# Two-pair attention and expert kernel on eight cores: the attention's operand stacks built from SBUF to SBUF, with another slot order

**Profile.** The page is one execution under the profiler, slowest core; times in us unless marked ns, Lnnn a source line. Parts: engine busy times, 40 slices in busy tenths (PEclk is TensorE's granted clock), DMA queues, the critical chain, the costliest instruction groups (busy, mean ns, idle before and its releaser), DMA issues.

```text
span 639.0 us, 7481 instructions; the slowest of 8 cores (634.5 to 639.0 us)
## 1 busy us (share of the span) xinstructions
PE 469.8 (74%) x2536; PEld 292.3 (46%) x2536; DVE 404.1 (63%) x826; ACT 261.7 (41%) x556; POOL 159.8 (25%) x95
## 2 busy tenths in 40 slices
PE   2226793989759983799989895585655966789994
PEld 1113351655425552697547662221123513667773
DVE  2436702462046412655446889999888889889994
ACT  1500140335401650325666873555323243336664
POOL 0560200011000200101010535253542262224444
PEclk9757576798955996899996896786876888889998
DMA  8798383004910293000013233233331230000001
GB/s 230 195 122 149 79 115 36 4 3 88 121 15 4 62 125 39 2 2 3 2 21 117 71 79 95 70 95 124 92 90 66 65 85 0 0 2 0 2 2 33
DMA packets 22429, 39.93 MB, mean 62 GB/s; under 512 B 2588, under 2 KB 12084, under 8 KB 21684
## 3 DMA queue, kind: packets, MB, share of 16 engines
q1 hardware_dynamic: 22392, 39.46, 29.6%
HBM read 33.95 MB, written 5.51 MB: 62 GB/s over the span
## 4 chain that ended last, share of the span: by engine, by line
DVE 32%; PE 29%; DMA 17%; ACT 8%; issue 7%; SPq 4%; POOL 2%; DVEq 0%; POOLq 0%; ACTq 0%
DVE ps_wide L1109 11%; DMA sb_stack<-part_scratch 9%; DMA part_scratch<-sb_parts 7%; PE ps_wide L606 4%; PE ps_wide L602 3%; DVE sb_stack L1188 3%; ACT ps_am L1483 3%; DVE sb_stack L1196 2%; DVE sb_mx L943 2%; SPq L477 2%; DVE sb_stack L1202 2%; PE ps_am L648 2%; ACT ps_bb L1483 2%; PE ps_am L733 2%; DVE sb_stack L1119 1%
## 5 line engine op out<-in xcount | busy, mean ns | idle before, releaser
L943 DVE TENSOR_REDUCE sb_mx<-ps_wide 128x2 f32<-128x512 f32 (+1 forms) x96 | 63.6, 689 | 65.5 <-PE ps_wide L606 65.5
L777 PE MATMUL ps_wide<-sb_stack,sb_first 128*128 128x512 f32 x128 | 81.5, 747 | 28.4 <-DVE sb_stack L1119 27.8
L1626 POOL TENSOR_TENSOR sb_stack<-sb_stack 128x1024 f32<-128x1024 f32 x32 | 75.2, 2353 | 106.4 <-DVE ps_wide L1109 78.2
L1386 ACT ACTIVATE sb_tmp<-ps_wide 128x384 f32<-128x384 f32 x128 | 56.5, 488 | 55.1 <-PE ps_wide L633 54.8
L602 PE MATMUL ps_wide<-sb_masks 128*128 128x256 bf16 (+1 forms) x96 | 40.8, 425 | 44.1 <-DMA sb_stack<-part_scratch 36.8
L777 PEld LDWEIGHTS ps_wide<-sb_stack,sb_first 128*128 128x128 f32 x128 | 25.0, 227 | 75.0 <-DVE sb_stack L1119 66.5
L1593 POOL TENSOR_TENSOR sb_tmp<-sb_tmp,sb_stack 128x512 f32<-128x512 f32 x32 | 41.9, 1310 | 64.5 <-ACT sb_stack L1519 64.3
L1615 POOL TENSOR_TENSOR sb_rstd<-sb_ve,sb_minus_half 128x4 f32<-128x4 f32 (+1 forms) x10 | 12.7, 1267 | 172.6 <-DVE sb_ve L1223 164.7
L606 PE MATMUL ps_wide<-sb_stack 72*128 72x256 bf16 (+1 forms) x256 | 53.3, 331 | 0.0
L1483 ACT ACTIVATE ps_am<-sb_tmp,sb_rest 128x255 f32<-128x255 f32 x64 | 27.8, 467 | 42.2 <-DVE ps_wide L1109 42.2
L648 PE MATMUL ps_am<-sb_tmp,sb_turned 128*32 128x256 f32 x256 | 43.2, 407 | 0.3
(11 more groups left out here) (176 smaller groups left out, 995.5 us busy)
## 6 DMA issues: line engine op xcount, KB each, us to landing
sb_stack<-part_scratch SPq DMA_DIRECT2D x32, 256.0 KB
sb_stack<-bc_scratch SPq DMA_DIRECT2D x32, 256.0 KB, 3.9
part_scratch<-sb_parts SPq DMA_DIRECT2D x36, 128.0 KB, 2.4
sb_res<-bc_scratch SPq DMA_DIRECT2D x16, 256.0 KB, 3.3
sb_tmp<-bc_scratch SPq DMA_DIRECT2D x16, 256.0 KB, 3.4
sb_stack<-in_gate_up SPq DMA_DIRECT2D x2, 1024.0 KB, 16.7
sb_stack<-in_w SPq DMA_DIRECT2D x1, 1024.0 KB, 13.4
sb_stack<-part_scratch SPq DMA_DIRECT2D x8, 128.0 KB
```

The lines of the kernel that those rows point to most:

```text
L777: mm(my.wide.buf(("y", chunks[c][0])), ident[:, :], my.hsr.buf(use), start=False, stop=(use[1:] == (NCH - 1, 1)), skip_group_check=True).t ...
L943: V.tensor_reduce(my.mx[:, 2 * s + qt, h0:h0 + heads], my.wide.buf(use).rearrange("p (h k) -> p h k", k=n), AX.X, ALU.max, negate=True).th ...
L1386: A(my.pr.buf(use), my.wide.buf(use)[:, 0:PROB], ACT.Exp, scale=SCALE).then_inc(my.wide.sem_free(use), 1)
L1626: G(my.dbr.buf(use).rearrange("p (j d t) -> p j d t", j=2, d=ND), my.brow[:, c % ROW_BUFS, :, :].unsqueeze(2).to_broadcast([P, 2, ND, S]), ...
```

**Timings so far.**

| what | us |
|---|---|
| median of 3 runs (640.78 to 642.75) | 642.38 |
| the profiled execution | 640.75 |
| its span on the slowest core | 639.0 |
| busy: PE / DVE / ACT / POOL | 469.8 / 404.1 / 261.7 / 159.8 |
| from 0 to 256 us, busy: PE / DVE | 169.7 / 98.3 |
| from 384 to 640 us, busy: PE / DVE | 184.0 / 225.6 |
| chain that ended last: DMA / SP queue | 17% / 4% of the span |
| PE idle for the loads of the stacks | 36.8 |

**Computes.**

```python
score = jnp.einsum('bhqd,bhkd->bhqk', q, k) / math.sqrt(HEAD_DIM)
score = jnp.where(causal[None, None], score, -jnp.inf)
attn = jax.nn.softmax(score, axis=-1)
out = jnp.einsum('bhqk,bhkd->bhqd', attn, v)
```

**Change tried.** q and k are split into a high and a low float32r word each. Copies from SBUF to SBUF put them on three blocks of 32 rows: q as four groups of four heads, k once per head with zeros in the rows of the other heads, so that every product runs over 128 rows. Per attention these are 60 copies issued by SP, besides 8 or 4 that clear rows of q; per pair 8 more set rows of ones, and the k tile is zeroed once, by POOL for one pair and by DVE for the other. The maxima are transposed by TensorE straight onto rows 96 to 103 and put into the q stack by ACT and DVE, with no DMA. The pass for the maxima uses one product over 512 columns per bank, on four banks. Probabilities have seven buffers instead of four; the expert weights get tiles of their own and are loaded later; and the strings of the slot order are all new (one line of one of them is shown).

```diff
-NPART = 3
-KS = NPART * NPART * HD
 STRIP = 32
-KM = KS + 2
+KS, KM = 0, 1
+HG = H // 4
+TOP = 3 * STRIP
+BLOCKS = (((0, 1), (2,)), ((0, 2), (1,)))
+STACK_DMAS = (HG + H) * 3
+CLEARED = (16 * 2 * HG, 16 * 3 * HG)
...
+            slots += [("max", a, s, g) for g in range(3)] + [("turn_max", a, s)]
+        slots += [("attend", a, s, g) for s in range(NSEQ) for g in range(HG)]
...
+        for n, before in enumerate((("max", 0, 1, 1), ("max", 1, 0, 1), ("max", 1, 1, 1))):
+            slots.insert(slots.index(before), ("split", n))
...
     "sync": (
-        "0010100000000000111011000101100000000001111100110101000111001000001111111111000100000100000110110101"
+        "0001100100110000000110000010000111111010010011001100101001010111100111101111100111100100010011000000"
...
+        with nc.sbuf_tensor(f"sb{n}_k_masked", [P, 16 * T], F32R) as ks:
+            self.ks, self.ks_f = ks[:, :].rearrange("p (h t) -> p h t", t=T), ks[:, :].bitcast(F32)
...
+        self.highs, self.lows = ([mine, k_word] for mine, k_word in zip((self.yhh, self.yhl), self.k_words))
+        self.top_high = yh
+        self.ones = turned[:, T:2 * T]
...
-        self.pr = Ring([tmp[:, b * PROB:(b + 1) * PROB] for b in range(4)], sem, "pr", probs, quiet=probs)
+        self.pr = Stream([tile[:, b * PROB:(b + 1) * PROB] for tile, n in ((tmp, 5), (yh_f, 2)) for b in range(n)], sem, "pr", probs)
...
+    def max_line(self, j):
+        return (self.wide, self.wide, self.am, self.bb)[j]
...
+            def ones(my):
+                sp.wait_ge(*my.zeroed.at(1))
+                sp.wait_ge(*my.steps.at(1))
+                for row in range(2 * HG):
+                    at, j = TOP + row, row % 4
+                    sp.dma_start(my.ks_f[at:at + 1, :].rearrange("p (g j t) -> p g j t", g=HG, t=T)[:, :, j, :],
+                                 my.ones[at:at + 1, :].unsqueeze(1).to_broadcast([1, HG, T])).then_inc(my.ones_in.sem, 16)
+            def clear(my, a):
                 if a == 0:
+                    sp.wait_ge(*my.norm.at(NORM_X))
+                    sp.wait_ge(*my.xbias_ready.at(1))
+                else:
+                    for h in (H - 2, H - 1):
+                        sp.wait_ge(*my.wide.filled(("st", 0, NSEQ - 1, h)))
+                for to in (q.bitcast(F32) for q in my.qs):
+                    sp.dma_start(to[TOP:TOP + 8, :], my.ks_f[TOP + 8:TOP + 16, 0:T]).then_inc(my.cleared.sem, 16)
+                    if a == 0:
+                        sp.dma_start(to[TOP + 8:P, :], my.ks_f[TOP + 8:P, 0:T]).then_inc(my.cleared.sem, 16)
+            def stack(my, a):
+                clear(my, a)
+                for low in range(2):
+                    for k, which in enumerate("qk"):
+                        if not low:
+                            sp.wait_ge(*my.high_out.at(2 * a + k + 1))
+                        elif a == 0:
+                            sp.wait_ge(*my.low_out.at(k + 1))
+                        else:
+                            sp.wait_ge(*my.wide.released((which, 1)))
+                        word = (my.highs, my.lows)[low][k].bitcast(F32)
+                        for block in BLOCKS[k][low]:
+                            for g in range(HG if k == 0 else H):
+                                n = STRIP if k == 0 else HD
+                                to = my.qs[g].bitcast(F32) if k == 0 else my.ks_f[:, g * T:(g + 1) * T]
+                                at = block * STRIP + (0 if k == 0 else g % 4 * HD)
+                                sp.dma_start(to[at:at + n, :], word[g * n:(g + 1) * n, :]).then_inc(my.stacked.sem, 16)
...
+            def late_loads(my, a, s, g):
+                if my is pairs[0] and (a, s, g) == (0, 0, 0):
+                    load(LOAD_EXPERTS0, experts0_loaded)
+                if my is pairs[0] and (a, s, g) == (0, 1, 0):
+                    load(LOAD_EXPERTS1, experts1_loaded)
+                    load(LOAD_LATE, late_loaded)
...
             def max_pass(my, a, s, g):
+                if s == 0 and g == 0:
+                    pe.wait_ge(*my.stacked.at(16 * STACK_DMAS * (a + 1)))
+                    pe.wait_ge(*my.cleared.at(CLEARED[a]))
+                    pe.wait_ge(*my.ones_in.at(16 * 2 * HG))
+                qt, n = (1, S) if g < 2 else (0, P)
+                heads = T // n
+                for j in range(4):
+                    use, line = ("max", a, s, 4 * g + j), my.max_line(j)
+                    h0 = heads * (4 * g + j) if g < 2 else heads * j
+                    pe.wait_ge(*line.emptied(use))
+                    bank = line.buf(use).rearrange("p (h k) -> p h k", k=n)
                     mm(bank[:, :, n - P:n], identb, mask_qk.unsqueeze(1).to_broadcast([P, heads, P]),
                        start=True, stop=False, skip_group_check=True)
+                    mm(bank, my.qs[h0 // 4][:, s * S + qt * P:s * S + (qt + 1) * P], my.ks[:, h0:h0 + heads, s * S:s * S + n],
+                       start=False, stop=True, skip_group_check=True).then_inc(line.sem_full(use), 1)
...
+            def max_turn(my, a, s):
+                pe.wait_ge(*my.doubled.at(NSEQ * a + s + 1))
+                for half in range(2):
+                    use = ("mT", a, s, half)
+                    pe.wait_ge(*my.wide.emptied(use))
+                    for i in range(2):
+                        for t in range(2):
+                            last = mm(my.wide.buf(use)[TOP:TOP + 8, (2 * i + t) * P:(2 * i + t + 1) * P],
+                                      my.mx[:, 2 * s + t, 2 * half + i, :, :].rearrange("p b j -> p (b j)"), ident,
+                                      start=True, stop=True)
                     last.then_inc(my.wide.sem_full(use), 1)
...
             def scores(my, a, s, h):
...
-                mm(dst[:, 0:S], my.ks[0:KM, h, s0:s0 + P], my.qs[0:KM, h, s0:s0 + S],
+                mm(dst[:, 0:S], my.ks[:, h, s0:s0 + P], my.qs[g][:, s0:s0 + S],
                    start=False, stop=True, skip_group_check=True)
-                mm(dst[:, S:PROB], my.ks[0:KM, h, s0 + P:s0 + S], my.qs[0:KM, h, s0 + P:s0 + S],
+                mm(dst[:, S:PROB], my.ks[:, h, s0 + P:s0 + S], my.qs[g][:, s0 + P:s0 + S],
                    start=False, stop=True, skip_group_check=True).then_inc(my.wide.sem_full(use), 1)
...
+            def lows(my, a):
+                for k, (which, src) in enumerate((("q", my.qf), ("k", my.kf))):
+                    dve.wait_ge(*my.high_out.at(2 * a + k + 1))
                     if a == 0:
+                        V.tensor_tensor(my.lows[k], src, my.highs[k], ALU.subtract).then_inc(my.low_out.sem, 1)
                     else:
+                        V.tensor_tensor(my.lows[k], my.wide.buf((which, 1)), my.highs[k], ALU.subtract)                            .then_inc(my.wide.sem_free((which, 1)), 1)
...
             def maximum(my, a, s, g):
+                n = S if g < 2 else P
+                for j in range(4):
+                    use, line = ("max", a, s, 4 * g + j), my.max_line(j)
+                    dve.wait_ge(*line.filled(use))
+                    top = (my.mx[:, 2 * s + 1, 2 * g + j // 2, 0, j % 2 * 2:j % 2 * 2 + 2] if g < 2
+                           else my.mx[:, 2 * s, j, 0, :])
+                    V.tensor_reduce(top, line.buf(use).rearrange("p (h k) -> p h k", k=n), AX.X, ALU.max, negate=True)\
+                        .then_inc(line.sem_free(use), 1)
+            def double_max(my, a, s):
+                for j in range(4):
+                    dve.wait_ge(*my.max_line(j).released(("max", a, s, 8 + j)))
+                V.tensor_copy(my.mx[:, 2 * s:2 * s + 2, :, 1, :], my.mx[:, 2 * s:2 * s + 2, :, 0, :])\
+                    .then_inc(my.doubled.sem, 1)
+            def top_rows(my, a, s):
+                dve.wait_ge(*my.cleared.at(CLEARED[a]))
+                dve.wait_ge(low_set, 1)
+                rows, cols = slice(TOP, TOP + 8), slice(s * S, (s + 1) * S)
                 for half in range(2):
+                    use = ("mT", a, s, half)
+                    dve.wait_ge(*my.high_top.at(2 * (NSEQ * a + s) + half + 1))
+                    for i in range(2):
+                        at = slice(i * S, (i + 1) * S)
+                        last = V.scalar_tensor_tensor(
+                            out=my.qs[2 * half + i][rows, cols], in0=my.top_high[rows, half * T + i * S:half * T + (i + 1) * S],
+                            scalar=low_rows[rows, 0:1], in1=my.wide.buf(use)[rows, at], op0=ALU.mult, op1=ALU.add)
+                    last.then_inc(my.wide.sem_free(use), 1)
...
+            V.memset(pairs[1].ks_f, 0.0).then_inc(pairs[1].zeroed.sem, 1)
...
+            def highs(my, a):
                 for k, (which, src) in enumerate((("q", my.qf), ("k", my.kf))):
                     if a == 0:
                         act.wait_ge(*my.qk_ready.at(k + 1))
                     else:
                         act.wait_ge(*my.wide.filled((which, 1)))
                         src = my.wide.buf((which, 1))
```

(196 more changed lines are left out.)

101 lines of the change are left out of this document (26 added, 75 removed).

**Predicted.** It took the first 260 us to be set by q and k's way into the stacks, then by the maxima's ring. 642.4 - 20 (stacks) - 18 (maxima) + 2 (zeroing the k tile) gave about 606 us, between 572 and 638.

**Effect.** New time over old: 1.104, so slower.

| | before | after |
|---|---|---|
| median, us | 641.58 | 708.07 |
| ratio (95% interval) | 1 | 1.104 (1.101 to 1.108) |
| span of the slowest core in the profiled execution | 639.0 | 706.5 |
| first product of the first expert layer starts, us | 265.4 | 352.6 |
| from there to the end, us | 373.6 | 353.9 |

The kernel became 10.4% slower; the prediction was 606 us, between 572 and 638. Medians are over all executions of a kernel; the ratios leave out those in which one die of the chip ran at a lower clock and took longer.

The account below looks back on a forecast made before the run.

Parts of the forecast that it names:

- the price of an issue: Copies of q and k into the stacks: 0.32 to 0.36 us each, 19 to 22 us of issues per stack.
- The stack was put at 23 us: Each stack of q and k: issues of 19 to 22 us plus 2.4 us to land, about 23 us.
- the slower rival: Stack copies cost 0.6 us each, 36 us of issue per stack, about 655 us in all; slower had chance 0.13.
- 20 of 32 us saved on the stacks: Four attentions' stacks: some 8 us less each, 32 in all; 20 counted, as the other pair fills part of the waits.
- The maxima: Pass for the maxima: one float32r product per bank and four banks, counted as 18 us saved.
- the way of the maxima over HBM: Maxima's path into the stacks: HBM way goes, for small work on PE, ACT and DVE, counted as nothing.
- Both prices of a bank: Bank of 256 keys in the maxima: 1.12 us before, 0.80 after, 0.32 us less for each of 64 banks.
- The one hop: Way of q and k into the stacks: one hop replaces two writes and a read of the scratch on the chain.
- The part ruled by VectorE: The half of the kernel ruled by DVE: stays, unless the new order overlaps it better.
- no engine is full where the change acts: First 260 us: no engine full; q and k's way into the stacks, then the maxima's ring, set the time.

**Why the prediction was wrong.**

**The main cause.** The changed kernel is slower because 60 small copies per attention are issued one after the other by SP, at 0.58 to 0.63 us each, and TensorE waits for them: the issues fill 39.9 us for the first stack, and TensorE stands idle for 128.3 us for the four, against 36.8 before. Three runs show it. With the same bytes in 24 copies the kernel took 610.0 us instead of 708.1, and TensorE's wait fell to 31.2 us. With 24 of the 60 copies issued by ScalarE, and nothing left out, it took 645.2 us. With the k copies cut to a quarter of their bytes and all issues kept, it took 719.7 us, and an issue still took 625 ns. The new slot order alone is not the cause: the order of before, carried over to the new slots, gave 704.5 us, and the 610.0 us were reached in the new order.

**The step that failed: the price of an issue.** The prediction took 0.32 to 0.36 us, from a 16 KB write of SBUF to HBM that had cost 318 ns, because the new k copies also have 16 KB. The measured price is 625 ns, one every 0.667 us. Bytes do not set it: copies of 4 and 16 KB took 625 ns, one of 64 KB 575 ns. The stack was put at 23 us and took 39.9 to issue. The other row at hand, 598 ns for the old 128 KB write, was the better guide, and it was used only for the slower rival. How much of the miss this one term makes can be estimated: the issues of the four stacks took 159 us together, and 62 us when each stack had 24 copies, and the time fell by 98 us, about one for one. At the predicted 19 to 22 us of issue per stack the kernel would then take some 624 to 636 us. So 72 to 84 of the 102 us between forecast and result are the price of an issue.

**The rival had the cause but not the size.** The prediction named a slower outcome, 655 us, if a copy costs 0.6 us: some 15 us too many per stack, four times. As written, that makes 606 + 60 = 666 us; the step to 655 is not given. Two more things were missing. The forecast took only 20 of 32 us saved on the stacks, since the other pair would fill part of the waits, but one queue serves both pairs and TensorE takes its slots in order, so it stood still for as long as 35.1 us at a stretch. And 16 rows of ones and 8 clearing copies keep SP issuing from 10.2 to 26.1 us, ahead of the first stack. Its first q word was ready at 21.9 us, so they put off the first copy by 4.3 us. Another 8 clearing copies take 5.8 us ahead of the second stack. These some 10 us were in the diff and in no term of the sum.

**The maxima.** The prediction counted 18 us from fewer products, and the work that replaces the way of the maxima over HBM as nothing. Busy time of masks and products fell only from 94.1 to 86.0 us, and the new transposes took 13 us more. Both prices of a bank were mis-sized. The old one was added up as 364 + 2 x 378 ns from mean durations, but pipelined products overlap: by busy time one product cost 35.6 us / 128 = 278 ns, a bank 0.92 us and not 1.12. The new product was priced at 438 ns and cost 25.4 us / 48 = 529 ns by the same measure (for the 48 in the "wide" ring), as part of them ran at the lower of the two clock levels: right after the idle 35.1 us the granted clock was 0.50 (1.2 GHz) for the first seven banks, with products of 0.76 to 0.78 us, and from 72.1 us on it was 0.99 (2.4 GHz), with products of 0.48 to 0.58 us. In time, at a granted clock of 0.50 in both kernels, a bank of the first pass started every 0.80 us before (eight from 55.91 to 62.31 us) and every 0.66 us after (seven from 67.52 to 72.14 us): 0.14 us less per bank and not 0.32, an estimated 9 us for 64 banks if all were spaced like these, against 13 us more for the transposes.

**What held.** The one hop did remove the transfers from the chain of work that ended last (DMA 17% to 1% of it). And the saving was there to be had: with 24 copies per stack the remaining changes together end 4.9% (4.6 to 5.2) below the kernel before, though that run leaves out the placing of k by heads. That its 610 us lie near the forecast of 606 is luck: its stacks took 15 to 16 us to issue, and the forecast had 19 to 22. The part ruled by VectorE was said to stay unless the new order overlaps it better. The stretch from the first expert layer on shortened from 374 to 354 us, and took 388 with the old order; but before the change part of the attention still lay in it, up to 324.6 us, so this does not show that VectorE's part itself got shorter. That no engine is full where the change acts holds in the mean of the first 260 us but not throughout: TensorE was busy for 29.0 of 32 us from 192 to 224 us, and for 30.5 of 32 from 288 to 320 us, still beside the second pair's attention.

**Two engines, and fewer copies.** With 24 of the 60 copies issued by ScalarE the two engines issued at once, at 625 and 632 ns a copy in the medians, and a stack's issues on SP fell from 39.9 to 23.9 us. The Trainium skill, "DMA: Bandwidth & Descriptors", section "Issuing engines are not separate DMA queues", says that issuing from several engines only saves the sequencer's time, "which is usually small relative to the DMA itself". That run agrees with the first half. A single copy agrees with the second, as the issue is the smaller part: 0.625 of about 2.0 us from the start of the issue to landing. But 60 issues stand one behind the other, and a landing is waited for only after the last, so here the issues fill 39.9 us. The Trainium skill, "DMA: Bandwidth & Descriptors", section "Rules for kernel authors", has it that many small transfers should be coalesced into one large one; the 98 us that fewer copies gave agree.

**What to carry to other kernels.**

Count the DMA issues before the bytes: when a change replaces few large transfers by many small ones, multiply their number by the issue time of a row of similar kind, add the issues that only clear or set rows, and ask which engine waits meanwhile. Where two rows bear on a price and differ by two, put the range and not the cheaper one into the sum. If the number of copies can't be cut, a second issuing engine shortens the queue (39.9 to 23.9 us here), but its own work then waits behind the issues.

**What the runs showed of the hardware.**

- The issue of a stack's SBUF-to-SBUF copy took 575 to 625 ns on SP in the medians, for 4 to 64 KB, where an old write of SBUF to HBM with 16 rows took 318 ns. Which property of the two makes the difference was not isolated.
- Copies of 8 rows took 50 ns longer to issue than copies of 32 rows, with less data (625 against 575 ns), and the k copies lost these 50 ns when they were made 32 rows high. The number of rows alone does not order the price: the clearing copies took 637 ns with 8 rows and 731 ns with 24.
- SP and ScalarE issued at the same time with hardly any loss: 625 and 632 ns per copy in the medians, where SP alone took 625 ns.
